# Softmax attention with 64-wide heads: values as the stationary operand, normalising before the transpose, four passes in one block

## The chip, the cores and the metric

One Trainium2 chip, one core. The time is the device time of one launch in microseconds. Every number below comes from the profile and the trace of the kernel as it was, or from its timed runs.

## What is computed

The program is a hybrid network on x of shape (8, 256, 128): eight residual layers, each `x = x + f(layernorm(x))`. The third, the only one that is changed, is this attention with 16 heads of width 64:

```python
qkv = (x @ w_qkv).reshape(b, n, 3, 16, 64)
q, k, v = ...                       # each b, head, n, 64
sim = einsum('bhid,bhjd->bhij', q * 64**-0.5, k)
attn = softmax(sim, axis=-1)
out = einsum('bhij,bhjd->bhid', attn, v)
return out.reshape(b, n, 1024) @ w_out
```

## The kernel before

The 8 sequences of 256 tokens are worked on as 4 **passes** of 512 tokens (2 sequences each). The residual `k.x` and all weights stay in SBUF, with features on the partitions and tokens along the free dimension. A layer is one block in which each engine runs its own instruction list in order; semaphores tie the lists together. Here `attend(wide_attention)` opens one block for each pass, so nothing of one pass overlaps the next.

**Head of a pass.** `norm_tensor`, `norm_scalar` and `norm_vector` (L193 to L221) compute the layer norm in two halves of 256 tokens, with filler matmuls of `keep_clock` (L189) between them. TensorE then makes the values of all heads, 8 matmuls of 512 columns (L1164), copied to `va` by ScalarE (L1255) and VectorE (L1299); `va` has a 65th column of ones for each head (L1287). Mixed in are the first three projections.

**Slots.** The attention runs over 16 slots i = (g, b): pair of heads g of 8, sequence b of 2. A slot has four 256x256 maps as (head m, half of the queries t). The steps, each engine in its own order:

- *project*: q (L1152, even n) or k (L1155, odd n) of a pair, 512 columns, into bank 7, three slots ahead. ScalarE rounds it to a high part (L1243, L1249), VectorE takes the low part (`low_part`, L1292) from the same bank. The next projection waits for the low part.
- *scores*: three products of parts (`cut_product`, L515 to L517) for each of the four maps, 12 matmuls of 64 rows and 256 columns, head 0 first, then head 1 (rows 64 to 127), into banks 0/1 or 2/3.
- *max*: one VectorE reduce over two banks (L1306).
- *probs*: four ScalarE exponentials with the maximum as bias, into `pin` (L1266).
- *turn*: eight TensorE transposes (L1191) into banks 4 and 5, copied to `pt` by ScalarE (bank 4, L1275) and by VectorE (bank 5, L1313).
- *weigh*: `pt` is the stationary operand and `va` streams, 8 products of 65 columns, each in two records (L1204), so that column 65 holds the sum of a row. VectorE inverts the sums (L1319) and scales the output into `on` (L1320).

In a turn of the loop, VectorE does: max(i), copy of pt(i-1), low_part(i+3), inverse and scaling of slot i-2. ScalarE does: the exponentials of slot i, the high part i+3, the copy of pt(i-1). TensorE does: scores(i), project(i+3), turn(i-1), weigh(i-2). GpSimd does nothing in this layer.

**Tail of a pass.** `on` has tokens on the partitions and is transposed back, 4 transposes for each of the 8 pairs (L1222), copied to `ot` (L1280, L1327), multiplied with `wout` (L1228, L1231), and added to the residual (L1329).

A matmul of plain float32 shows as two records; operands typed fp32r (the parts of q and k) as one.

The change also calls four helpers that other layers use: `prepare_tensor`, `prepare_scalar` and `prepare_gpsimd` (L523 to L550, the layer norm over 512 tokens, with the last product on GpSimd) and `keep_clock`.

## Time and profile before

| what | value |
|---|---|
| timed runs, median of 3 | 2230.11 us (2229.96 to 2239.77) |
| the profiled execution, its time | 2238.06 us |
| its span | 2236.3 us |
| granted TensorE clock over the span | 0.958 |
| TensorE matmul busy over the span | 88% |
| VectorE, ScalarE, GpSimd busy over the span | 72%, 40%, 26% |
| this layer (four passes) | from 339.6 to 788.1 us |

In a row of the timeline, the first number is the start in us and the second how long the group lasts; `xN` is the number of instructions merged in the row; in brackets stands how long the engine had been idle before and what released it. `PE` rows are matmuls, `PEld` rows weight loads. Ends of matmul rows are modelled. In a row of stretches, each engine has its busy time in us and the number of its instructions. The granted clock is 1.00 at 2.4 GHz and 0.50 at 1.2 GHz.

### The profile page before, as it was taken

How to read it: one execution, taken by the hardware profiler on the slowest of the kernel's cores; microseconds unless marked ns; L12 is line 12 of the kernel's file. 1: busy time of each engine (PE TensorE's matmuls, PEld its weight loads, DVE VectorE, ACT ScalarE, POOL GpSimd, SP SyncE). 2: the span in 40 equal slices, each digit the busy share in tenths (PEclk: the TensorE clock that was granted, in tenths of full speed). 3: DMA queues.
4: the chain of work that ended last, by engine and by line, in shares of the span. 5: the costliest groups of instructions: out<-in, count | busy, mean ns of one | idle time of the engine just before them, and what ended most of it. 6: DMA issues, size and time to landing. Idle time of an engine off the chain costs nothing. (4 is left out here: it accounts for less than half of the span.)

```text
span 2236.3 us, 25436 instructions
## 1 busy us (share of the span) xinstructions
PE 1957.4 (88%) x8468; PEld 1145.9 (51%) x8468; DVE 1621.3 (72%) x3008; ACT 894.2 (40%) x1871; POOL 582.8 (26%) x497
## 2 busy tenths in 40 slices
PE   5779999999999989989888789987888887888998
PEld 2235656868686855556666545542222232324555
DVE  4867884545555558865655578867999999996887
ACT  2115544444444444434544523334444354333322
POOL 3842320000000022221011000005767777670000
PEclk9979999999999989999999999998999999999999
DMA  5000000000000000010000000000000000000000
GB/s 220 1 0 1 1 1 1 1 1 1 1 1 1 1 1 1 1 38 1 1 1 1 1 1 1 1 0 15 0 15 1 15 1 15 1 0 0 1 0 19
DMA packets 9633, 20.20 MB, mean 9 GB/s; under 512 B 1056, under 2 KB 8224, under 8 KB 8608
## 3 DMA queue, kind: packets, MB, share of 16 engines
q1 hardware_dynamic: 9504, 18.59, 2.5%
q8 instruction: 68, 1.11, 0.2%
q14 instruction: 61, 0.50, 0.1%
HBM read 14.39 MB, written 1.05 MB: 7 GB/s over the span
## 5 line engine op out<-in xcount | busy, mean ns | idle before, releaser
L1771 POOL TENSOR_TENSOR ssm_hc<-ssm_h,ssm_cm 128x512 f32<-128x512 f32 x256 | 334.7, 1309 | 135.0 <-DVE ssm_h L1854 135.0
L1854 DVE TENSOR_TENSOR_SCAN ssm_h<-banks,ssm_dbx 128x512 f32<-128x512 f32 x256 | 309.8, 1211 | 2.3 <-DVE ssm_dbx L1846 2.3
L515 PE MATMUL banks<-ffn_x_high,up_high 128*128 128x512 f32 x544 | 289.7, 532 | 5.8 <-ACT ffn_s1g L990 2.7
L1655 PE MATMUL banks<-ssm_hc,const 128*128 128x512 f32 x512 | 266.0, 600 | 12.3 <-DVE ssm_gated L1829 9.3
L550 POOL TENSOR_TENSOR x_norm<-x_centred,x_square 128x512 f32<-128x512 f32 x24 | 35.5, 1481 | 919.5 <-ACT x_square L545 919.0
L1746 ACT ACTIVATE banks<-banks,a_neg 128x510 f32<-128x510 f32 x256 | 167.2, 659 | 242.5 <-PE banks L1642 241.6
L516 PE MATMUL banks<-ffn_x_low,up_high 128*128 128x512 f32 x544 | 219.1, 403 | 0.0
L517 PE MATMUL banks<-ffn_x_high,up_low 128*128 128x512 f32 x544 | 218.7, 402 | 0.0
L1465 ACT ACTIVATE ffn_th<-banks 128x512 f32<-128x512 f32 (+1 forms) x136 | 81.4, 598 | 274.7 <-PE banks L517 225.6
L1846 DVE TENSOR_TENSOR ssm_dbx<-banks,ssm_bm 128x512 f32<-128x512 f32 x256 | 170.9, 668 | 19.4 <-PE banks L1645 18.7
L1642 PE MATMUL banks<-ssm_packed,half 96*128 96x510 bf16 x256 | 101.3, 396 | 73.2 <-DVE ssm_h L1854 66.1
L1415 PE MATMUL banks<-ffn_a,weights 128*128 128x512 f32 (+1 forms) x272 | 143.7, 609 | 22.7 <-DVE ffn_a L1505 21.9
L1266 ACT ACTIVATE wide_pin2p<-banks,wide_low2p 128x256 f32<-128x256 f32 x256 | 100.5, 475 | 151.2 <-DVE wide_low2p L1306 151.2
L1642 PEld LDWEIGHTS banks<-ssm_packed,half 96*128 96x128 bf16 x256 | 24.9, 97 | 261.4 <-DVE ssm_h L1854 235.8
L456 ACT ACTIVATE rot_pin4p<-rot_pin4p,rot_low4p 128x128 f32<-128x128 f32 (+1 forms) x256 | 113.1, 443 | 99.1 <-DVE rot_low4p L491 99.1
L515 PEld LDWEIGHTS banks<-ffn_x_high,up_high 128*128 128x128 f32 x544 | 104.7, 192 | 87.1 <-issue 39.4
L1487 DVE SCALAR_TENSOR_TENSOR ffn_p<-ffn_th,banks 128x512 f32<-128x512 f32 (+1 forms) x136 | 93.2, 686 | 66.4 <-ACT ffn_th L1465 65.6
L516 PEld LDWEIGHTS banks<-ffn_x_low,up_high 128*128 128x128 f32 x544 | 105.0, 193 | 54.5 <-issue 38.9
L1655 PEld LDWEIGHTS banks<-ssm_hc,const 128*128 128x128 f32 x512 | 97.9, 193 | 56.2 <-POOL ssm_hc L1771 20.7
L1204 PE MATMUL banks<-wide_va2p,wide_pt2p 128*128 128x65 f32 x1024 | 123.6, 274 | 3.3 <-DVE wide_on2p L1320 3.3
L1204 PEld LDWEIGHTS banks<-wide_va2p,wide_pt2p 128*128 128x128 f32 x1024 | 121.0, 194 | 3.7 <-issue 3.7
L491 DVE CUSTOM_DVE_ANT_0 rot_pin4p<-banks,const 128x128 f32<-128x128 f32 (+1 forms) x256 | 75.9, 354 | 58.4 <-PE banks L386 58.4
(258 smaller groups left out, 3863.9 us busy)
## 6 DMA issues: line engine op xcount, KB each, us to landing
ssm_packed<-ssm_parts SPq DMA_DIRECT2D x48, 64.0 KB, 2.0
up_whole<-in_up SPq DMA_DIRECT2D x1, 2304.0 KB, 16.2
weights<-in_weights SPq DMA_DIRECT2D x1, 2048.0 KB, 21.4
up_whole<-in_up SPq DMA_DIRECT2D x1, 2048.0 KB, 8.1
const<-in_const SPq DMA_DIRECT2D x1, 1426.5 KB, 6.4
half<-in_half SPq DMA_DIRECT2D x1, 1408.0 KB, 9.7
weights<-in_weights SPq DMA_DIRECT2D x1, 1168.0 KB, 23.9
weights<-in_weights SPq DMA_DIRECT2D x1, 1152.0 KB, 11.2
```

The costliest lines, as they stand in the source:

```text
L456: ins = act.activation(pin[:, i % 2, m, cols], pin[:, i % 2, m, cols], ACT.Exp, bias=low[:, i % 2, 2 * m + t:2 * m + t + 1], scale=-1.0, a ...
L515: pe.matmul(out, w_high, x_high, start=True, stop=False)
L516: pe.matmul(out, w_high, x_low, start=False, stop=False)
L517: return pe.matmul(out, w_low, x_high, start=False, stop=True)
L1204: ins = pe.matmul(out[:, t, m, :], pt[:, i % 2, m, key * L + t * P:key * L + (t + 1) * P], va[:, 2 * b + key, 2 * g + m, :], start=(key == ...
L1415: pe.matmul(k.bank[5][:], w("sd" if n == 0 else f"d{n - 1}")[0:rows, :], a[0:rows, g % 2, :], start=(n == 0), stop=(n == N - 1)).then_inc( ...
L1642: pe.matmul(two(k.bank[DELTA[i % AHEAD]])[:, :, 1:], pick, two(packed[0:96, p % 2, 0, g, :])[:, :, 1:], start=True, stop=True) \
L1655: pe.matmul(k.bank[5][:], k.c("hot")[:, P - row:2 * P - row], hc[:, i % HOLD, :], start=(i % NP == 0), stop=(i % NP == NP - 1)).then_inc(s ...
L1746: act.activation(spot_i, spot_i, ACT.Exp, scale=k.a_neg[:, i % NP:i % NP + 1]).then_inc(s["da"], 1)
L1771: pool.tensor_tensor(hc[:, i % HOLD, :], h[:, i % HOLD, :], cm[:, i // NP % 2, :], ALU.mult) \
L1846: dve.tensor_tensor(dbx[:, i % AHEAD, :], k.bank[DELTA_X[i % AHEAD]][:], bm[:, i // NP % 2, :], ALU.mult) \
L1854: dve.tensor_tensor_scan(h[:, n % HOLD, :], k.bank[DELTA[n % AHEAD]][:], dbx[:, n % AHEAD, :], 0.0, ALU.mult, ALU.add).then_inc(s["h"], 1)
```

## The change

`wide_attention` becomes one block for all 4 passes: 64 slots in one loop (i = 0 to 63, 16 for each pass; `at_slot` is i modulo 16), and two more turns to drain it.

- *weigh*: `va` (64 columns for a head) is the stationary operand and `pt` streams 256 columns: 4 products, the two heads of a pair in different halves of the output partitions of bank 6. The output is born with features on the partitions. ScalarE copies it to `ot` every second slot. The ones column, `on`, the scaling by VectorE and the 32 transposes of each pass's tail go.
- *normalising*: the four exponentials give their row sums (`accum_out`), VectorE inverts them (`invert`), GpSimd multiplies `pin` by them in place (4 instructions of 256 columns), and only then comes *turn*. `pin` has 3 buffers instead of 2.
- *scores*: the same 12 matmuls, but head 0 and head 1 alternate.
- *copies*: VectorE does both copies of `pt`; ScalarE does neither.
- *values*: of the 8 value products of a pass, 4 run in slots 11 to 14 of the pass before (for the first pass in the head) and 4 in slots 3 to 6 of the pass itself, all through bank 7.
- *norm* of the next pass: in slots 7 and 8, also through bank 7.
- *output*: 8 matmuls with `wout` into bank 6, in turns i = 18, 34 and 50, and after the loop.

In a turn of the new loop VectorE does: copies of pt(i-2), invert(i-1), max(i), low_part(i+3), then a values copy or the residual. ScalarE does: exponentials of slot i, high(i+3), norm, the `ot` copy. TensorE does: scores(i), project(i+3), weigh(i-2) or output, norm or values, turn(i-1).

The diff (removed lines are left out, since they stand in the kernel above):

```diff
+def wide_attention(k, tag):
...
+    G, HP = 2, H // 2
+    NS = HP * NB
+    ALL = PASSES * NS
+    RING = 3
+    s = k.semaphores("wide", ["proj", "high", "low", "v", "v_in", "scores", "max", "probs", "rden", "scaled", "turned",
+                              "pt", "pv", "ot", "y", "done"] + PREP)
...
+    pair_of = lambda i: (i // NS, i % NS // NB, i % NB)
...
+        va = sb("va", [P, NT, H, DB])
+        pin = sb("pin", [P, RING, 2, T])
         pt = sb("pt", [P, 2, 2, T])
...
+        low, den, rden = sb("low", [P, RING, 4]), sb("den", [P, RING, 4]), sb("rden", [P, RING, 4])
+        ot = sb("ot", [P, HP, T])
...
+            issued = {"v": 0, "proj": 0, "centre": 0, "var": 0}
+            def norm(p, n):
+                if p >= 1:
+                    pe.wait_ge(s["low"], issued["proj"])
+                    pe.wait_ge(s["v_in"], issued["v"])
+                prepare_tensor(k, pe, s, p, n)
+                issued[("centre", "var")[n]] = p + 1
+            def project(n):
+                p, pair = n // NS, n // 2
+                pe.wait_ge(s["n_out"], p + 1)
+                pe.wait_ge(s["n_copy"], issued["centre"])
+                pe.wait_ge(s["n_ln"], issued["var"])
+                if n >= 1:
+                    pe.wait_ge(s["low"], n)
+                    pe.wait_ge(s["v_in"], issued["v"])
+                pe.matmul(k.bank[7][:], wcol(n % 2 * HP + pair % HP), k.xn[:, p % 2, :], start=True, stop=True) \
+                    .then_inc(s["proj"], 1)
+                issued["proj"] = n + 1
+            def values(c, bank):
+                p, half, j = c // 8, c % 8 // 4, c % 4
+                pe.wait_ge(s["n_out"], p + 1)
+                if bank == 7:
+                    pe.wait_ge(s["low"], issued["proj"])
+                    pe.wait_ge(s["v_in"], issued["v"])
                 first = at + (2 * H * DB) + half * 512
...
+                pe.matmul(k.bank[bank][:], k.xn[:, p % 2, j * P:(j + 1) * P], k.weights[G][:, first:first + 512],
                           start=True, stop=True).then_inc(s["v"], 1)
+                issued["v"] = c + 1
             def scores(i):
...
+                p, g, b = pair_of(i)
+                pe.wait_ge(s["low"], 2 * (i // 2) + 2)
                 if i >= 2:
                     pe.wait_ge(s["probs"], i - 1)
                 else:
...
+                    pe.wait_ge(s["v_in"], 4)
+                r = i // 2 % 2
+                for t in range(2):
+                    for n, (one, other) in enumerate(((0, 0), (0, 1), (1, 0))):
+                        for m in range(2):
+                            rows = slice(64 * m, 64 * m + 64)
+                            ins = pe.matmul(k.bank[2 * (i % 2) + m][:, t * L:(t + 1) * L],
+                                            q[one][rows, r, b * L + t * P:b * L + (t + 1) * P],
+                                            kk[other][rows, r, b * L:(b + 1) * L], start=(n == 0), stop=(n == 2))
                 ins.then_inc(s["scores"], 1)
             def turn(i):
...
+                pe.wait_ge(s["scaled"], i + 1)
                 if i >= 1:
...
+                    pe.wait_ge(s["pt"], i)
                 for m in range(2):
                     for key in range(2):
                         for t in range(2):
                             ins = pe.transpose(k.bank[4 + m][:, key * L + t * P:key * L + (t + 1) * P],
...
+                                               pin[:, i % RING, m, t * L + key * P:t * L + (key + 1) * P], k.c("ident"))
                 ins.then_inc(s["turned"], 1)
             def weigh(i):
...
+                p, g, b = pair_of(i)
+                pe.wait_ge(s["pt"], i + 1)
+                pe.wait_ge(s["v_in"], 8 * p + 4 * (g // 4) + 4)
+                if b == 0 and i >= 2:
+                    pe.wait_ge(s["ot"], i // 2)
+                if i % NS == 0 and p >= 1:
+                    pe.wait_ge(s["done"], p)
+                for key in range(2):
+                    for m in range(2):
+                        ins = pe.matmul(k.bank[6][64 * m:64 * m + 64, b * L:(b + 1) * L], va[:, 2 * b + key, 2 * g + m, :],
+                                        pt[:, i % 2, m, key * L:(key + 1) * L], start=(key == 0), stop=(key == 1))
                 ins.then_inc(s["pv"], 1)
...
+            def output(p):
+                pe.wait_ge(s["ot"], HP * (p + 1))
+                for g in range(HP):
+                    ins = pe.matmul(k.bank[6][:], k.w(G, "wout")[:, g * P:(g + 1) * P], ot[:, g, :],
+                                    start=(g == 0), stop=(g == HP - 1))
+                ins.then_inc(s["y"], 1)
+            norm(0, 0)
+            keep_clock(k, pe, WARM["first"], bank=5)
+            norm(0, 1)
+            keep_clock(k, pe, WARM["first"], bank=5)
+            project(0)
...
+            for i in range(ALL + 2):
+                p, at_slot = i // NS, i % NS
+                if i < ALL:
                     scores(i)
...
+                if i + 3 < ALL:
+                    project(i + 3)
+                edge = i >= NS + 2 and (i - 2) % NS == 0
+                if edge:
+                    output(p - 1)
+                elif i >= 2:
+                    weigh(i - 2)
+                if at_slot == 7 and p + 1 < PASSES:
+                    norm(p + 1, 0)
+                if at_slot == 8 and p + 1 < PASSES:
+                    norm(p + 1, 1)
+                if 11 <= at_slot < 15 and p + 1 < PASSES:
+                    values(8 * (p + 1) + at_slot - 11, 7)
+                if 3 <= at_slot < 7 and p < PASSES:
+                    values(8 * p + 4 + at_slot - 3, 7)
+                if 1 <= i <= ALL:
                     turn(i - 1)
...
+                if edge:
                     weigh(i - 2)
...
+            output(PASSES - 1)
             keep_clock(k, pe, WARM["residual"], bank=3)
...
+            def high(n):
+                part, r = (q, kk)[n % 2], n // 2 % 2
+                act.wait_ge(s["proj"], n + 1)
+                if n >= 4:
+                    act.wait_ge(s["scores"], 2 * (n // 2) - 2)
+                act.activation(part[0][:, r, :], k.bank[7][:], ACT.Copy,
+                               scale=float(DB) ** -0.5 if n % 2 == 0 else 1.0).then_inc(s["high"], 1)
+            prepare_scalar(k, act, s, 0, 0)
+            prepare_scalar(k, act, s, 0, 1)
+            for n in range(3):
+                high(n)
+            for i in range(ALL + 2):
+                p, at_slot = i // NS, i % NS
+                if i < ALL:
                     act.wait_ge(s["max"], i + 1)
...
+                    if i >= RING:
+                        act.wait_ge(s["turned"], i - RING + 1)
                     for m in range(2):
                         for t in range(2):
...
+                            cols, n = slice(t * L, (t + 1) * L), 2 * m + t
+                            ins = act.activation(pin[:, i % RING, m, cols], k.bank[2 * (i % 2) + m][:, cols], ACT.Exp,
+                                                 bias=low[:, i % RING, n:n + 1],
+                                                 accum_out=den[:, i % RING, n:n + 1])
                     ins.then_inc(s["probs"], 1)
...
+                if i + 3 < ALL:
+                    high(i + 3)
+                if at_slot == 7 and p + 1 < PASSES:
+                    prepare_scalar(k, act, s, p + 1, 0)
+                if at_slot == 8 and p + 1 < PASSES:
+                    prepare_scalar(k, act, s, p + 1, 1)
+                if i >= 2 and i % 2 == 1:
+                    pair = (i - 2) // 2
+                    act.wait_ge(s["pv"], i - 1)
+                    if pair >= HP:
+                        act.wait_ge(s["y"], pair // HP)
+                    act.activation(ot[:, pair % HP, :], k.bank[6][:], ACT.Copy).then_inc(s["ot"], 1)
+        @block.gpsimd
+        def _(pool):
+            prepare_gpsimd(k, pool, s, 0)
+            for i in range(ALL):
+                pool.wait_ge(s["rden"], i + 1)
+                for m in range(2):
+                    for t in range(2):
+                        n, part = 2 * m + t, pin[:, i % RING, m, t * L:(t + 1) * L]
+                        ins = pool.tensor_scalar(part, part, rden[:, i % RING, n:n + 1], 1.0, ALU.mult, ALU.mult)
+                ins.then_inc(s["scaled"], 1)
+                if i % NS == 8 and i // NS + 1 < PASSES:
+                    prepare_gpsimd(k, pool, s, i // NS + 1)
         @block.vector
         def _(dve):
...
             dve.wait_ge(k.loaded, 16)
...
+            def low_part(n):
+                (high, low), scale = ((q, float(DB) ** -0.5), (kk, 1.0))[n % 2]
+                r = n // 2 % 2
+                dve.wait_ge(s["high"], n + 1)
+                dve.scalar_tensor_tensor(low[:, r, :], k.bank[7][:], scale, high[:, r, :].bitcast(F32),
+                                         ALU.mult, ALU.subtract).then_inc(s["low"], 1)
+            def values(c, bank):
+                p, half, j = c // 8, c % 8 // 4, c % 4
+                dve.wait_ge(s["v"], c + 1)
+                if p >= 1:
+                    dve.wait_ge(s["pv"], NS * (p - 1) + 8 * (half + 1))
+                dve.tensor_copy(va[:, j, 8 * half:8 * half + 8, :], k.bank[bank].rearrange("p (h e) -> p h e", e=DB)) \
+                    .then_inc(s["v_in"], 1)
+            def residual(p):
+                dve.wait_ge(s["y"], p + 1)
+                dve.tensor_tensor(k.x[:, p, :], k.x[:, p, :], k.bank[6][:], ALU.add).then_inc(s["done"], 1)
+            def invert(i):
+                dve.wait_ge(s["probs"], i + 1)
+                dve.reciprocal(rden[:, i % RING, :], den[:, i % RING, :]).then_inc(s["rden"], 1)
+            low_part(0)
+            for j in range(NT):
+                values(j, j)
+            low_part(1)
+            low_part(2)
+            for i in range(ALL + 2):
+                p, at_slot = i // NS, i % NS
+                if i >= 2:
+                    dve.wait_ge(s["turned"], i - 1)
+                    if i >= 4:
+                        dve.wait_ge(s["pv"], i - 3)
+                    dve.tensor_copy(pt[:, i % 2, 0, :], k.bank[4][:])
+                    dve.tensor_copy(pt[:, i % 2, 1, :], k.bank[5][:]).then_inc(s["pt"], 1)
+                if 1 <= i <= ALL:
+                    invert(i - 1)
+                if i < ALL:
                     dve.wait_ge(s["scores"], i + 1)
...
+                    dve.tensor_reduce(low[:, i % RING, :],
                                       k.banks[:, 2 * (i % 2):2 * (i % 2) + 2, :].rearrange("p m (t c) -> p (m t) c", c=L),
                                       AX_X, ALU.max, negate=True).then_inc(s["max"], 1)
...
+                if i + 3 < ALL:
+                    low_part(i + 3)
+                if 11 <= at_slot < 15 and p + 1 < PASSES:
+                    values(8 * (p + 1) + at_slot - 11, 7)
+                if 3 <= at_slot < 7 and p < PASSES:
+                    values(8 * p + 4 + at_slot - 3, 7)
+                if i >= NS + 2 and (i - 2) % NS == 0 and i < ALL + 2:
+                    residual(p - 1)
+            residual(PASSES - 1)
```

## Rows read from the trace of the kernel before

**Rows 1.** The page: the span, and part 1, busy time of each engine.

```profile
span 2236.3 us, 25436 instructions
PE 1957.4 (88%) x8468; PEld 1145.9 (51%) x8468; DVE 1621.3 (72%) x3008; ACT 894.2 (40%) x1871; POOL 582.8 (26%) x497
```

**Rows 2.** Stretches (PE, PEld, DVE, ACT, POOL, clock): the layer; one pass's slots.

```profile
339.60:788.10 448.50, 424.21 (x2760) 325.04 (x2760) 228.44 (x368) 193.84 (x440) 0.00 (x0) 0.95 0.00 1
...
357.60:431.20 73.60, 71.77 (x550) 61.05 (x550) 45.35 (x70) 38.05 (x91) 0.00 (x0) 0.98 0.00 1
```

**Rows 3.** The timeline of one steady slot of the second pass, 498.4 to 503.6 us.

```profile
498.15 1.13 PE L1155 MATMUL banks<-x_norm,weights 128*128 128x512 f32 x2
...
498.31 1.23 DVE L1306 TENSOR_REDUCE wide_low2p<-banks 128x4 f32<-128x1024 f32 x1 [0.33 <-PE banks L517]
...
499.11 1.04 PE L1191 MATMUL banks<-const,wide_pin2p 128*128 128x128 f32 x8
...
499.57 1.57 ACT L1266 ACTIVATE wide_pin2p<-banks,wide_low2p 128x256 f32<-128x256 f32 x4 [2.37 <-DVE wide_low2p L1306]
...
499.98 1.90 PE L1204 MATMUL banks<-wide_va2p,wide_pt2p 128*128 128x65 f32 x16
...
501.01 0.62 ACT L1249 ACTIVATE wide_k_high2p<-banks 128x512 fp32r<-128x512 f32 x1
...
501.66 0.69 DVE L1292 SCALAR_TENSOR_TENSOR wide_k_low2p<-banks,wide_k_high2p 128x512 fp32r<-128x512 f32 x1 [0.78 <-ACT wide_k_high2p L1249]
...
501.81 0.38 PE L515 MATMUL banks<-wide_k_high2p,wide_q_high2p 64*128 64x256 f32 x1
...
502.27 0.17 DVE L1319 RECIPROCAL wide_rden2p<-banks 128x4 f32<-128x4 f32 x1
...
502.48 0.42 DVE L1320 TENSOR_TENSOR wide_on2p<-banks,wide_rden2p 128x256 f32<-128x256 f32 x1
...
502.85 0.28 PE L517 MATMUL banks<-wide_k_high2p,wide_q_low2p 64*128 64x256 f32 x1
...
503.06 1.12 PE L1152 MATMUL banks<-x_norm,weights 128*128 128x512 f32 x2
503.22 1.23 DVE L1306 TENSOR_REDUCE wide_low2p<-banks 128x4 f32<-128x1024 f32 x1 [0.32 <-PE banks L517]
```

**Rows 4.** The timeline of VectorE in the first two slots of the first pass.

```profile
357.62 1.23 DVE L1306 TENSOR_REDUCE wide_low2p<-banks 128x4 f32<-128x1024 f32 x1 [1.48 <-PE banks L517]
...
361.58 1.22 DVE L1306 TENSOR_REDUCE wide_low2p<-banks 128x4 f32<-128x1024 f32 x1
```

**Rows 5.** The timeline of ScalarE in the other attention: exponentials with row sums.

```profile
1041.10 0.49 ACT L456 ACTIVATE rot_pin4p<-rot_pin4p,rot_low4p 128x256 f32<-128x256 f32 x1
1041.50 0.19 ACT L456 ACTIVATION_READ_ACCUMULATOR rot_pin4p<-rot_pin4p,rot_low4p 128x1 f32 x1
1041.59 0.39 ACT L456 ACTIVATE rot_pin4p<-rot_pin4p,rot_low4p 128x128 f32<-128x128 f32 x1
```

**Rows 6.** The timeline of VectorE there: two copies out of PSUM, back to back.

```profile
1040.58 1.02 DVE L501 COPY rot_pt4p<-banks 128x384 f32<-128x384 f32 x2
```

**Rows 7.** The timeline of TensorE in the first head: four value products back to back.

```profile
351.82 3.60 PE L1164 MATMUL banks<-weights,x_norm 128*128 128x512 f32 x8
```

**Rows 8.** Groups of GpSimd by form: count, busy us and mean ns of one, idle before.

```profile
L1044 POOL TENSOR_SCALAR ffn_hl<-ffn_hl 128x512 f32<-128x512 f32 x72 | 44.4, 617 | 16.5 <-DVE ffn_hl L1061 12.0
L550 POOL TENSOR_TENSOR x_norm<-x_centred,x_square 128x512 f32<-128x512 f32 x24 | 35.5, 1481 | 919.5 <-ACT x_square L545 919.0
```

**Rows 9.** Two adjoining stretches (columns as rows 2), then TensorE's timeline there.

```profile
358.90:362.30 3.40, 1.57 (x14) 1.13 (x13) 1.33 (x2) 2.04 (x5) 0.00 (x0) 1.00 0.00 0
362.30:365.70 3.40, 3.40 (x15) 2.45 (x15) 1.22 (x3) 2.65 (x6) 0.00 (x0) 0.50 0.00 0
...
361.72 1.51 PE L1152 MATMUL banks<-x_norm,weights 128*128 128x512 f32 x2 [1.83 <-DVE wide_k_low2p L1292]
363.02 1.91 PE L1191 MATMUL banks<-const,wide_pin2p 128*128 128x128 f32 x8
```

More of the change, by code:

```diff
@@ L1145, in _ @@
             pe.wait_ge(k.w_loaded[G], 16)
-            norm_tensor(k, pe, s, p)
-            def project(g, which):
-                if which == 0:
-                    if g >= 1:
-                        pe.wait_ge(s["k_low"], g)
-                    pe.matmul(k.bank[7][:], wcol(g), k.xn[:, 0, :], start=True, stop=True).then_inc(s["q"], 1)
-                else:
-                    pe.wait_ge(s["q_low"], g + 1)
-                    pe.matmul(k.bank[7][:], wcol(HP + g), k.xn[:, 0, :], start=True, stop=True).then_inc(s["k"], 1)
@@ L1157, in _ @@
-            for n in range(2 * NT):
-                j, half = n // 2, n % 2
-                if n in (0, 2, 4):
-                    project(n // 4, n // 2 % 2)
-                if n >= 6:
-                    pe.wait_ge(s["v_act" if n % 2 == 0 else "v_dve"], (n - 6) // 2 + 1)
+            issued = {"v": 0, "proj": 0, "centre": 0, "var": 0}
[5 more added lines that the diff above has]
+                issued[("centre", "var")[n]] = p + 1
@@ L1282, in _ @@
         @block.vector
         def _(dve):
-            link = chained(dve, s["dve"])
             dve.wait_ge(k.loaded, 16)
-            norm_vector(k, dve, s)
-            link(dve.memset(va[:, :, :, DB:DB + 1], 1.0))
-            def low_part(g, which):
-                (high, low), scale = ((q, float(DB) ** -0.5), (kk, 1.0))[which]
-                dve.wait_ge(s["qc" if which == 0 else "kc"], g + 1)
-                dve.scalar_tensor_tensor(low[:, g % 2, :], k.bank[7][:], scale, high[:, g % 2, :].bitcast(F32),
-                                         ALU.mult, ALU.subtract).then_inc(s["q_low" if which == 0 else "k_low"], 1)
@@ new lines, in invert @@
+            def invert(i):
+                dve.wait_ge(s["probs"], i + 1)
+                dve.reciprocal(rden[:, i % RING, :], den[:, i % RING, :]).then_inc(s["rden"], 1)
+            low_part(0)
+            for j in range(NT):
+                values(j, j)
+            low_part(1)
[11 more added lines that the diff above has]
+                if i < ALL:
```

133 lines of the change are left out of this document (4 added, 129 removed).

## The prediction

> **What bounds the kernel now.** The page gives TensorE 88% of the span [rows 1], but that is an average over eight layers. The stretches say that this layer takes 448.5 us of it, with VectorE busy for half and ScalarE for 43% of that time [rows 2]. The profiled execution took 2238.06 us, 8 us over the median of 2230.11; I sum against the profile and move the result down by 8.
>
> The timeline of one steady slot shows the limit. From reduce to reduce it takes 4.91 us (498.31 to 503.22) [rows 3]. TensorE is full in it: project from 498.15, turn from 499.11, weigh from 499.98, scores from 501.81, the next project at 503.06, so 0.96 + 0.87 + 1.83 + 1.25 = 4.91. The reduce waited for it, but for 0.32 us only. Read the same rows for the other chain: reduce start to exponentials 1.26, exponentials to high part 1.44, high to low part 0.65, low part to inverse 0.61, inverse to scaling 0.21, scaling 0.42, together 4.59, then the 0.32. **This loop through VectorE and ScalarE is only 0.3 us shorter than TensorE's slot.** Each step waits for the one before: the low part needs the high part, and ScalarE makes that only after the slot's exponentials. The first slot of a pass, with nothing to copy or scale, confirms it: 357.62 to 361.58 is 3.96 = 1.26 + 1.44 + 0.65 + 0.61 [rows 4]. The copy of pt(i-1) costs nothing today, because it lies in VectorE's gap beside the exponentials.
>
> **The change, part by part.** Times are counted from the start of a slot's reduce.
>
> *The plain slot.* VectorE's new order is max(i), low_part(i+3), two copies of pt(i-1), invert(i), max(i+1). ScalarE still makes high(i+3) after the exponentials of slot i. So the loop stays and grows:
> - reduce to exponentials: 1.26 [rows 3];
> - four exponentials, now with row sums. Without sums the pitch is 1.44/4 = 0.36. With a sum, start to start is 1041.59 - 1041.10 = 0.49, of which the read takes the end [rows 5]. So 1.96. Its bounds are 1.44 (sums free) and 2.2 (each read's full 0.19 added); I take 1.96, the same shape;
> - high to low part 0.65, low part to the first copy 0.61 [rows 3];
> - two copies of 512 columns: in pairs, two of 384 take 1.02 [rows 6], a pitch of 0.47; for 512 columns the pitch after a 0.69 us instruction is the 0.61 of the low part [rows 3]. So 1.22, bounds 0.94 and 1.38. They are now on the path, since they come behind the low part;
> - inverse to reduce 0.21.
>
> Sum 1.26 + 1.96 + 0.65 + 0.61 + 1.22 + 0.21 = **5.91 us**, against 4.91. With the bounds it is 5.1 to 6.3. What goes (scaling 0.42, TensorE's 0.32) is less than what comes.
>
> *What hides beside it.* TensorE needs 0.96 for project and 0.87 for turn. Scores: 12 matmuls start within 1.04 us [rows 3]; alternating heads may bring it to 0.7, or leave 1.25. Weigh: 4 products of 256 columns, each half of a 512 product, whose pitch is 3.60/4 = 0.9 less the tail, 0.86 [rows 7]: 1.7 if they run one by one, 0.9 if the two halves of the array work at once. So 3.4 to 4.8 of 5.91: TensorE's relief is hidden. If the loop went, TensorE's 4.8 would be next. GpSimd scales after the inverse and before turn. A one-source instruction of 512 columns takes 617 ns, a product of two tensors 1481 [rows 8]. Four of 256 columns cost 1.4 (half of 0.69) to 3.0 (half of the slower one), and I take 1.7, as the first is the same kind. The cover: turn(i-1) must end before the copies at 4.48 and takes 1.07, so GpSimd has until 3.3. ScalarE loses its pt copy (0.6 a slot) and gets the ot copy (0.3 a slot): both beside VectorE's turn.
>
> *The slots with values or norm.* The value product sits between weigh and turn in TensorE's order, and bank 7 makes it wait for low_part(i+3). With L the start of that low part: its end 0.69, product at L + 0.75, turn(i-1) at L + 1.71 (a 512 product to the next, 0.96 [rows 3]), copies of pt(i-1) at L + 2.78. A plain slot has them at L + 0.61. So +2.17 us. VectorE's values copy is done in between (L + 2.6). The norm's matmuls in slots 7 and 8 stand at the same place: the same 2.17, while Square, Copy, Ln, Exp on ScalarE end before the next exponentials, and GpSimd's product follows scaled(8). Count: 8 value slots in each of three passes and 4 in the last are 28, norm slots 6: 34 x 2.17 = **73.8 us**.
>
> *The clock.* In those slots TensorE stands still from the end of weigh (about 1.1) to L + 0.75 = 4.62, 2.5 to 3.5 us. Today the pause of 1.83 us before 361.72, with another just ahead of it, was followed by a stretch at 0.50 of the clock (362.3 to 365.7), while the steady slots hold 0.98 [rows 2, 9]. At the lower level eight transposes took 1.91 instead of 1.04 us [rows 9, 3], and a product 0.9 more. Where the half clock falls on product and turn, the copies come 0.9 + 0.9 later; I count 1.1 on average for 34 slots: **37 us**. Bounds 0 and 1.8 each, 0 to 61. The Trainium skill (TensorE: Matmul & The Clock Gate, HAM oscillation) says that TensorE's pauses between groups of matmuls make the clock fall back in every turn of a loop; the trace agrees where such a pause lies. By it the sum holds these 37 us, without it they are gone.
>
> *The edges.* In turns 18, 34 and 50 the output (8 x 0.86 = 6.9 us, starting 0.3 before the reduce) stands ahead of turn and weigh; residual and the copies of pt follow at about 7.7, weigh 1.1, scores 0.9, the next reduce near 10.1: 4.2 over a plain slot, x3 = 12.6.
>
> *Head and tail.* Head: norm with 512 columns, GpSimd's product, three projections with their parts in series, four value copies between: about 18 us to the first reduce, as the 18.0 today (339.6 to 357.62). Tail from the last reduce: exponentials 3.3, inverse 0.2, scaling 1.7, turn 1.1, copies 1.3, weigh 1.1, ot 0.7, output 7.1, residual 0.7 are 17.2, and 2 for a low clock. The last two intervals have no low part: 2 x 2.3 = 4.6 less.
>
> **Sum:** 18 + 63 x 5.91 (372.3) - 4.6 + 73.8 + 37 + 12.6 + 19.2 = 528.3 us for the layer, against 448.5: +80. Profile 2318, median **2310 us**, 3.6% slower. Gone are three heads and tails (about 33 us each, 112 for a pass less 16 slots), and the longer slots eat them.
>
> **Rivals.**
> 1. *The clock holds.* Transposes and products may be close enough. For it: the pause between weigh and product is short if weigh runs one by one. Against: rows 9. The 37 and the tail's 2 go: 2271.
> 2. *The pipeline pays (the other sign).* The slot keeps its 4.91, and values and norm fall into TensorE's gaps, because VectorE's two copies again run beside the exponentials. For it: VectorE and ScalarE are busy for only half the time, and three heads and tails go. Then 18 + 63 x 4.91 + 12.6 + 17.2 = 357, 91 less: 2139; with the +2.17 slots it is 431 and 2213. It decides below 5.2 us for a slot with the clock holding. Against it is the order of the two lists: the copies stand behind the low part, and the low part behind the exponentials.
> 3. *GpSimd becomes the bound.* A scaling with a per-partition factor is in no row. At 1.3 us each (the whole time of the two-tensor form at its fastest use) four take 5.2, past the 3.3 that are covered: +1.9 for some 29 plain slots, +55: 2365. The Trainium skill (GPSIMD Engine Reference, Key points) names contention with VectorE where VectorE has two SBUF inputs or uses two ports; VectorE reads PSUM in nearly all of this loop, so by that page it would not arise, and no run here shows it yet.
> 4. *The clock falls in plain slots too*, where TensorE works only 3.4 to 4.8 of 5.91 us. Then a slot needs 7 us or so for a part of the time: 2370 and more.
>
> **How the numbers follow.** The forecast has 0.50, the first rival 0.17, the second 0.13 (mostly faster, its end near the loop's lower bound gives 2213 to 2240), GpSimd 0.10, the low clock everywhere 0.05, anything else 0.05. The forecast's own terms reach from 2310 - 37 - 30 (clock, sums) to 2310 + 24 + 25. The range of 8 in 10 is 2240 to 2365: it holds the forecast, the first rival and GpSimd's nearer half, and leaves out the second rival and the worst clock. A measurement of this kernel can tell about 0.5%, 11 us. Faster 0.14, same 0.06, slower 0.80.
>
> **What would show it.** The new trace should have: reduce to reduce near 5.9 us in slots 9, 10, 15, 16, with the wait before low_part ended by ScalarE's high part; 8 to 9.5 us in slots 3 to 8 and 11 to 14, with the copies of pt waiting for turn; exponentials with sums 0.49 apart; one scaling near 0.4 us; a granted clock of 0.50 for stretches in those slots, some 0.8 to 0.9 over the layer; TensorE's share of this layer's time down. I am wrong if a plain slot takes 5.2 us or less, if the value slots are no longer than plain ones, or if the layer lasts less than 448 us.

## The result, and the profile after

The changed kernel takes **2289.53 us** (median of 4 runs, 2283.32 to 2292.71) against 2232.64 us of the kernel before (4 runs on the same chip, 2229.96 to 2239.77). The ratio is 1.0247, 95% interval 1.0222 to 1.0271: slower. Forecast were 2310 us in a range of 2240 to 2365, and slower. The profiled execution took 2288.20 us. Its page, span and busy time, answers to [rows 1]:

```profile
span 2286.4 us, 24533 instructions
PE 1893.7 (83%) x7783; PEld 1027.4 (45%) x7783; DVE 1620.4 (71%) x2996; ACT 881.2 (39%) x2055; POOL 705.9 (31%) x757
```

TensorE has 64 us less work, VectorE and ScalarE as much as before, GpSimd 123 us more, and the program takes 50 us longer. So no engine became full: the time went into waits. The stretches of the new kernel, with the columns of [rows 2]: the whole layer, one plain slot, the tail, then two adjoining pieces, the first with the value product of one slot and the transposes behind it, the second with what follows.

```profile
336.30:833.00 496.70, 360.35 (x2075) 206.34 (x2075) 227.52 (x356) 180.70 (x624) 123.22 (x260) 0.92 0.00 1
363.14:368.72 5.58, 4.93 (x32) 2.56 (x32) 3.08 (x7) 2.43 (x9) 1.85 (x4) 1.00 0.00 0
811.50:833.00 21.50, 15.94 (x59) 7.42 (x59) 4.57 (x9) 3.02 (x10) 3.69 (x8) 0.84 0.00 0
374.00:377.40 3.40, 3.40 (x22) 2.42 (x20) 1.30 (x3) 0.00 (x0) 0.00 (x0) 0.64 0.02 5
377.40:382.00 4.60, 2.33 (x16) 0.83 (x12) 2.11 (x5) 2.42 (x9) 1.85 (x4) 1.00 0.00 0
```

The layer takes 496.7 us instead of 448.5: 48.2 of the 50.1 us that the span grew by. Its mean granted clock fell from 0.95 to 0.92, and the fourth line shows where: the mean is 0.64 over the value product and the transposes behind it, after which it is 1.00 again.

**A plain slot**, from reduce to reduce (363.14 to 368.72), in the timeline. It answers to [rows 3]:

```profile
363.14 1.20 DVE L1375 TENSOR_REDUCE wide_low<-banks 128x4 f32<-128x1024 f32 x1
363.32 1.85 POOL L1324 TENSOR_SCALAR wide_pin<-wide_pin,wide_rden 128x256 f32<-128x256 f32 x4 [3.71 <-DVE wide_rden L1356]
...
364.05 1.08 PE L1227 MATMUL banks<-wide_pt,wide_va 128*64 128x256 f32 x8
364.38 0.47 ACT L1299 ACTIVATE wide_pin<-banks,wide_low 128x256 f32<-128x256 f32 x1 [3.15 <-DVE wide_low L1375]
364.75 0.19 ACT L1299 ACTIVATION_READ_ACCUMULATOR wide_pin<-banks,wide_low 128x1 f32 x1
364.84 0.47 ACT L1299 ACTIVATE wide_pin<-banks,wide_low 128x256 f32<-128x256 f32 x1
...
365.23 1.09 PE L1213 MATMUL banks<-const,wide_pin 128*128 128x128 f32 x8
...
366.19 0.61 ACT L1283 ACTIVATE wide_k_high<-banks 128x512 fp32r<-128x512 f32 x1
...
366.83 0.69 DVE L1338 SCALAR_TENSOR_TENSOR wide_k_low<-banks,wide_k_high 128x512 fp32r<-128x512 f32 x1 [2.50 <-ACT wide_k_high L1283]
...
367.44 0.68 DVE L1369 COPY wide_pt<-banks 128x512 f32<-128x512 f32 x1
...
368.04 0.68 DVE L1370 COPY wide_pt<-banks 128x512 f32<-128x512 f32 x1
368.64 0.17 DVE L1356 RECIPROCAL wide_rden<-wide_den 128x4 f32<-128x4 f32 x1
368.72 1.19 DVE L1375 TENSOR_REDUCE wide_low<-banks 128x4 f32<-128x1024 f32 x1
```

Follow the loop: reduce to exponentials 1.24, four exponentials with sums 4 x 0.45 (364.38 to 366.19) = 1.81, high to low part 0.64, low part to copy 0.61, copy 0.60, copy 0.60, inverse 0.08; sum 5.58. Nothing in it waits for TensorE. The brackets name the one wait that matters: VectorE stands for 2.50 us and is released by ScalarE's high part. The transposes (365.23) end before the low part begins, so the copies could have run in that gap, and don't, because they stand behind the low part in VectorE's list.

**A slot with a value product**, the one from 368.72 to 378.08 (its rows from the low part on):

```profile
372.40 0.69 DVE L1338 SCALAR_TENSOR_TENSOR wide_q_low<-banks,wide_q_high 128x512 fp32r<-128x512 f32 x1 [2.49 <-ACT wide_q_high L1283]
373.20 2.04 PE L1185 MATMUL banks<-weights,x_norm 128*128 128x512 f32 x2 [3.30 <-issue]
375.03 1.72 PE L1213 MATMUL banks<-const,wide_pin 128*128 128x128 f32 x8
375.28 0.69 DVE L1347 COPY wide_va<-banks 128x512 f32<-128x512 f32 x1 [2.18 <-PE banks L1185]
376.79 0.69 DVE L1369 COPY wide_pt<-banks 128x512 f32<-128x512 f32 x1 [0.82 <-PE banks L1213]
```

TensorE stood still for 3.30 us, then does the value product at 1.2 GHz (the granted clock is 0.50 from 373.20 to 375.03) and the transposes partly so (0.61 from there to 376.80), and the copies of `pt` start 4.39 us after the low part instead of 0.61. Of the 34 long slots (28 with a value product, 6 with the norm) 16 take 7.75 to 7.81 us and 18 take 8.5 to 9.9. The sum is 286.9 us, 22.4 us over 34 x 7.78.

**The balance of the layer**: head 16.9 (to the reduce at 353.18), 26 plain intervals 141.7 (5.57 each; the first 4.39 and the last two, which have no low part, 4.50), long slots 286.9, three edges of 9.93 each 29.8, tail 21.5 from the last reduce at 811.53; together 496.7 us.

### The profile page after: what moved, and what is told of

Read it like the earlier page. It is cut to its first block and busy times, and to the rows that moved or that the text cites. A ratio compares the mean times of both kernels' runs of the same rounds, so it can differ in the third digit from the quotient of the medians.

```text
span 2286.4 us, 24533 instructions
## 1 busy us (share of the span) xinstructions
PE 1893.7 (83%) x7783; PEld 1027.4 (45%) x7783; DVE 1620.4 (71%) x2996; ACT 881.2 (39%) x2055; POOL 705.9 (31%) x757
## 3 DMA queue, kind: packets, MB, share of 16 engines
q8 instruction: 63, 1.03, 0.2%
## 5 line engine op out<-in xcount | busy, mean ns | idle before, releaser
L1324 POOL TENSOR_SCALAR wide_pin<-wide_pin,wide_rden 128x256 f32<-128x256 f32 x256 | 118.2, 483 | 353.5 <-DVE wide_rden L1356 353.5
L1299 ACT ACTIVATE wide_pin<-banks,wide_low 128x256 f32<-128x256 f32 x256 | 118.0, 473 | 274.9 <-DVE wide_low L1375 274.9
L550 POOL TENSOR_TENSOR x_norm<-x_centred,x_square 128x512 f32<-128x512 f32 x28 | 40.6, 1449 | 492.2 <-ACT x_square L545 491.7
L1041 POOL TENSOR_SCALAR ffn_hg<-ffn_hg 128x512 f32<-128x512 f32 x72 | 44.3, 616 | 240.1 <-DVE ffn_hg L1061 240.1
```

Source lines behind the costliest of these rows:

```text
L1299: ins = act.activation(pin[:, i % RING, m, cols], k.bank[2 * (i % 2) + m][:, cols], ACT.Exp, bias=low[:, i % RING, n:n + 1], accum_out=den ...
L1324: ins = pool.tensor_scalar(part, part, rden[:, i % RING, n:n + 1], 1.0, ALU.mult, ALU.mult)
```

## The experiments

Every variant starts from the changed kernel. Below, "plain", "long" and "edge" are the distances from reduce to reduce in slots that have nothing beside them, a value product or norm, or the output. Loop is from the first reduce of the layer to the last. The changed kernel has 5.57, 8.44 on average (7.78 at full clock), 9.93 and 458.4 us.

The loop is the finer measure. The layers ahead of this one are the same in all these kernels, and yet this layer starts anywhere between 335.1 and 341.7 us in the profiled executions, and the kernel before had medians from 2230.8 to 2237.4 us in five series of runs. A difference of 6 or 7 us between two totals therefore says little by itself.

**1. The high part ahead of the exponentials.** One line of ScalarE's list is moved.

```diff
             for i in range(ALL + 2):
                 p, at_slot = i // NS, i % NS
+                if i + 3 < ALL:
+                    high(i + 3)
                 if i < ALL:
                     act.wait_ge(s["max"], i + 1)
...
-                if i + 3 < ALL:
-                    high(i + 3)
```

> One edit to the changed kernel: in ScalarE's turn the high part i+3 stands ahead of the exponentials of slot i, not behind them. The theory of the loop (exponentials, high part, low part, two copies, inverse, reduce in series): the low part moves into VectorE's gap beside the exponentials, the loop is cut, and what is left is inverse, scaling, turn, copies, which the last two slots of the profile show as 4.50 us. Plain slots 5.57 to 4.5, slots with values or norm 8.4 to 5.4, total about 130 us less: 2157. The theory that TensorE's pauses and low clock are the cost: no more than the 22 us of the low clock, 2265 or above. The theory that GpSimd's scaling is the cost: no change, 2290.

Measured: 2164.30 us (2161.18 to 2172.51), ratio to the kernel before 0.969 (0.9662 to 0.9719). Plain 4.49, long 5.39, edge 10.4, loop 332.9, 125.4 less than that of the changed kernel. Its timeline of a plain slot:

```profile
434.00 0.17 DVE L1356 RECIPROCAL wide_rden<-wide_den 128x4 f32<-128x4 f32 x1
434.09 1.19 DVE L1375 TENSOR_REDUCE wide_low<-banks 128x4 f32<-128x1024 f32 x1
434.26 1.84 POOL L1324 TENSOR_SCALAR wide_pin<-wide_pin,wide_rden 128x256 f32<-128x256 f32 x4 [3.55 <-DVE wide_rden L1356]
...
435.39 0.69 DVE L1338 SCALAR_TENSOR_TENSOR wide_q_low<-banks,wide_q_high 128x512 fp32r<-128x512 f32 x1
...
436.15 1.09 PE L1213 MATMUL banks<-const,wide_pin 128*128 128x128 f32 x8 [0.42 <-POOL wide_pin L1324]
...
437.28 0.69 DVE L1369 COPY wide_pt<-banks 128x512 f32<-128x512 f32 x1 [1.20 <-PE banks L1213]
437.89 0.68 DVE L1370 COPY wide_pt<-banks 128x512 f32<-128x512 f32 x1
438.49 0.17 DVE L1356 RECIPROCAL wide_rden<-wide_den 128x4 f32<-128x4 f32 x1
```

The low part now follows the reduce with no wait. The new loop is another one: inverse to scaling 0.26, four scalings 1.89, transposes to the first copy 1.13, two copies 1.21; 434.00 to 438.49 is 4.49. The chain that the prediction had put in the way of the rewrite was in the way; without it the rewrite beats the kernel before by 3%.

**2. Fillers for the clock.** Ten matmuls that nobody waits for (`keep_clock` on bank 5) ahead of the value products and the norm's matmuls in the slots.

```diff
+                if (3 <= at_slot < 7 or (p + 1 < PASSES and (at_slot in (7, 8) or 11 <= at_slot < 15))) and p < PASSES:
+                    keep_clock(k, pe, 10, bank=5)
                 if at_slot == 7 and p + 1 < PASSES:
                     norm(p + 1, 0)
```

> One edit: in the 34 slots with values or norm, ten filler matmuls (bank 5, 512 columns, bf16, about 2.2 us) stand in TensorE's pause ahead of the value product. Theory: the pause brings the half clock, which costs 22 us over the 34 slots (8.44 us on average against 7.78 at the full clock); with fillers the granted clock stays near 1.00 in these slots, all of them take 7.8, total 2268. Rival: the fillers delay the product or the clock falls all the same: 2285 or more.

Measured: 2268.21 us (2267.34 to 2268.47), ratio 1.0148 (1.0123 to 1.0174). Loop 435.3, 23.1 us less. The stretch from the start of the layer to the last reduce, in the filled kernel:

```profile
340.40:792.60 452.20, 389.54 (x2332) 208.17 (x2356) 221.50 (x350) 177.39 (x614) 118.87 (x252) 1.00 0.00 1
```

Its clock is 1.00, against 0.93 over the same part of the changed kernel (336.30 to 811.53). All 34 long slots take 7.74 to 7.80, and the others are what they were. So the half clock cost 22 us and no more, and a slot is 2.2 us longer with the clock at full speed: that part is order, not clock.

**3. ScalarE copies one bank again**, at the head of its turn; VectorE copies the other. TensorE waits for both.

```diff
+                if i >= 2:
+                    act.wait_ge(s["turned"], i - 1)
+                    if i >= 4:
+                        act.wait_ge(s["pv"], i - 3)
+                    act.activation(pt[:, i % 2, 0, :], k.bank[4][:], ACT.Copy).then_inc(s["pt_act"], 1)
                 if i < ALL:
                     act.wait_ge(s["max"], i + 1)
...
-                    dve.tensor_copy(pt[:, i % 2, 0, :], k.bank[4][:])
```

> Half of one part undone: ScalarE copies bank 4 into pt again, at the head of its turn, and VectorE copies bank 5 alone. Theory of the loop: one copy (0.60 us) leaves the chain in each of 63 slots, plain slots 5.57 to 4.97, total 38 less: 2252. Rival (ScalarE has no room, or the copies were hidden): no change, 2290.

Measured: 2254.85 us (2 runs, 2253.55 to 2256.15), ratio 1.009. Plain 4.97 (5.57 less one copy's 0.60), long at full clock 7.42, loop 432.2. The second copy was on the path at its full pitch in plain slots. In long ones only 0.36 came back: there the copies wait for the transposes. So the expectation was wrong in charging one copy to every slot: the loop is 26.2 us shorter, not 38, and that the total fell by 35 is luck, since the difference lies outside this loop.

**4. The transposes ahead of the value product and the norm** on TensorE; VectorE's copy of the values moves behind the next copies of `pt` (that part of the edit is left out below).

```diff
                 elif i >= 2:
                     weigh(i - 2)
+                if 1 <= i <= ALL:
+                    turn(i - 1)
                 if at_slot == 7 and p + 1 < PASSES:
                     norm(p + 1, 0)
...
-                if 1 <= i <= ALL:
-                    turn(i - 1)
                 if edge:
                     weigh(i - 2)
```

> Order alone: TensorE does turn ahead of the values or norm matmul, and VectorE's values copy stands behind the next copies of pt. Theory: the long slots are long because turn waits behind a product that waits for the low part. Then value slots fall from 8.4 to 6.3 and norm slots to 5.6, plain slots stay at 5.57, total 78 less: 2212. Rival: they are long by the low clock or by the value product's own work, so 0 to 25 less: 2265 to 2290.

Measured: 2227.22 us (8 runs, 2223.77 to 2232.69), ratio 0.9966 (0.9949 to 0.9983), about level with the kernel before. Plain 5.57, long 6.55, loop 396.7, 61.7 less than that of the changed kernel. It missed its number by 15 us, and the timeline says why:

```profile
379.50 0.69 DVE L1338 SCALAR_TENSOR_TENSOR wide_k_low<-banks,wide_k_high 128x512 fp32r<-128x512 f32 x1 [2.49 <-ACT wide_k_high L1283]
380.29 1.10 PE L1185 MATMUL banks<-weights,x_norm 128*128 128x512 f32 x2 [1.46 <-issue]
381.32 0.39 PE L1201 MATMUL banks<-wide_k_high,wide_q_high 64*128 64x256 f32 x2
...
382.34 1.23 DVE L1380 TENSOR_REDUCE wide_low<-banks 128x4 f32<-128x1024 f32 x1
```

The product still waits for the low part, and the scores stand behind it in TensorE's list: 0.79 + 1.03 + 1.02 = 2.84 from low part to reduce, 1 us more than the copies need. Only one of two things queued behind the product had been moved. The pause is now 1.46 us, and one long slot of 34 was above 6.56.

**5. Both orders together** (1 and 4).

> The two order edits together: high part ahead of the exponentials, turn ahead of values and norm, values copy behind the copies of pt. Theory: plain slots 4.5 (inverse, scaling, turn, copies), value slots 4.8, where TensorE's own work (4.6 us) is nearly the bound: total about 150 less, 2137, below the kernel before (2232). Rival: once the loop is cut TensorE is the bound in value slots and the second edit brings nothing over the first.

Measured: 2158.31 us (2154.28 to 2163.55), ratio 0.9667 (0.9636 to 0.9698). Plain 4.50, long 5.2, loop 324.2. The intervals of 1 and 5 overlap; the loop is 8.7 us shorter. The low part is early now, so the product no longer waits for it, and moving the transposes buys 0.2 a slot. The expectation (long 4.8, total 2137) fell short by 21 us. In the trace the projection now waits for VectorE's copy of the values (released at 385.90 by the copy that began at 385.08), and that copy stands behind both copies of `pt`. From projection to projection it is 5.20: weigh after 1.03, transposes 1.01, first copy 1.13, second 0.61, values copy 0.60, projection 0.82.

**6. GpSimd works twice.** Four more scalings of a spare tile ahead of the signal.

```diff
+                for m in range(2):
+                    for t in range(2):
+                        part = spare[:, m, t * L:(t + 1) * L]
+                        ins = pool.tensor_scalar(part, part, rden[:, i % RING, 2 * m + t:2 * m + t + 1], 1.0, ALU.mult, ALU.mult)
                 ins.then_inc(s["scaled"], 1)
```

> GpSimd's work doubled: four more scalings of the same shape on a spare tile in each slot, ahead of the signal to turn (3.7 us instead of 1.85). Theory of the loop: the scaling is covered up to some 3.0 us; turn then starts at 3.9 and ends at 5.0 where the copies stood at 4.3, so plain slots take 0.8 more (26 x 0.8 = 21) and the long ones nothing: 2311. Rival (GpSimd's scaling is on the path): 1.85 more in every slot, +117: 2405.

Measured: 2313.17 us (2 runs, 2312.18 and 2314.16), ratio 1.0367. Plain 6.0 to 6.3 (eight between 6.6 and 7.5), long 7.8 at full clock as before, loop 477.8, 19.4 more. Twice GpSimd's work costs 24 us where the doubled work is 64 x 1.85 = 118. The loop of experiment 1 with 1.85 more is 6.3, and from inverse to inverse the plain slots show it (778.29 to 784.59), also where the reduces stand only 6.0 apart because late scores had held up the first of them. Hence at one helping of work GpSimd's loop, 4.49, stood 1.1 us below the 5.57 and was hidden.

**7. The high part first, and ScalarE's copy** (1 and 3).

> Both edits to ScalarE's turn together: the high part ahead of the exponentials and ScalarE's copy of bank 4 at the head. What is left of a plain slot after the first edit is 4.49 us: inverse, scaling, turn, two copies. With one copy in that chain: 3.9, where TensorE's own work (scores 0.8, project 1.0, weigh 1.1, turn 1.0) is 3.9 too. Slots with values or norm 5.39 to 4.8. Total 30 to 38 us less than 2164: 2130. Rival (ScalarE, with copy, high part, four exponentials and the ot copy, has become the bound): plain slots stay at 4.4, 2160.

Measured: 2146.97 us (2143.09 to 2147.71), ratio 0.9607 (0.9577 to 0.9638). Plain 4.00, long 5.39, edge 10.8, loop 321.0. Plain slots behaved as expected, long ones did not move at all, and so the total missed its number by 17 us. Its rows from the low part of one long slot to that of the next show why:

```profile
372.68 0.69 DVE L1345 SCALAR_TENSOR_TENSOR wide_k_low<-banks,wide_k_high 128x512 fp32r<-128x512 f32 x1 [0.46 <-ACT wide_k_high L1285]
...
373.48 1.10 PE L1185 MATMUL banks<-weights,x_norm 128*128 128x512 f32 x2 [0.45 <-issue]
...
374.41 1.04 PE L1214 MATMUL banks<-const,wide_pin 128*128 128x128 f32 x8
...
375.38 0.39 PE L1201 MATMUL banks<-wide_k_high,wide_q_high 64*128 64x256 f32 x2
...
376.28 1.12 PE L1173 MATMUL banks<-x_norm,weights 128*128 128x512 f32 x2
...
377.44 0.60 ACT L1285 ACTIVATE wide_q_high<-banks 128x512 fp32r<-128x512 f32 x1 [1.36 <-PE banks L1173]
...
378.08 0.69 DVE L1345 SCALAR_TENSOR_TENSOR wide_q_low<-banks,wide_q_high 128x512 fp32r<-128x512 f32 x1 [0.46 <-ACT wide_q_high L1285]
```

This is a third loop, in which no copy of `pt` stands: low part to product 0.80, transposes 0.93, scores 0.97, projection 0.90, high part 1.16, low part 0.64, together 5.40. Bank 7 ties it: the product waits for the low part, and the next projection, whose low part is next, stands behind product, transposes and scores in TensorE's list. Putting the transposes ahead of the product takes them out of it.

**8. The heads one after the other in scores**, as before the change.

```diff
-                for t in range(2):
-                    for n, (one, other) in enumerate(((0, 0), (0, 1), (1, 0))):
-                        for m in range(2):
+                for m in range(2):
+                    for t in range(2):
+                        for n, (one, other) in enumerate(((0, 0), (0, 1), (1, 0))):
```

> One part of the change undone: scores go through head 0 and then head 1, as before, not by turns. Theory: the alternation saves TensorE some 0.4 us a slot (12 matmuls in 0.7 us instead of 1.04 between first and last start), but that lies beside the loop in plain slots, so the total stays: 2290, within 7. Rival (TensorE is on the path): 0.35 x 63 more, 2312.

Measured: 2295.63 us (2290.30 to 2302.24), ratio 1.028 (1.0236 to 1.0325): its interval overlaps with the changed kernel's. Plain 5.57 as before, edges 10.27, where scores are on the path and undoing costs 0.34. The loop is 465.6, 7.2 longer: 1.0 of it in the edges and 4.7 in the 18 long slots at the low clock, which take 9.28 on average instead of 9.02. Taking turns is worth little while the loop through ScalarE rules.

**9. Exponentials without row sums** (`den` is set to 1 once instead).

```diff
-                                                 bias=low[:, i % RING, n:n + 1],
-                                                 accum_out=den[:, i % RING, n:n + 1])
+                                                 bias=low[:, i % RING, n:n + 1])
```

> The exponentials give no row sums; the factors are a constant 1, so the normalising is left out of the result, while inverse, scaling and all waits stay. Theory: the exponentials are on the path, with a pitch of 0.36 instead of 0.45, so 0.36 less a slot in all 63: plain slots 5.57 to 5.2, total 23 less: 2267. Rival (sums are hidden): 2290.

Measured: 2265.15 us (2 runs, 2261.59 and 2268.72), ratio 1.014. Plain 5.20. Its ScalarE in one slot:

```profile
366.40 1.57 ACT L1299 ACTIVATE wide_pin<-banks,wide_low 128x256 f32<-128x256 f32 x4 [1.95 <-DVE wide_low L1375]
367.84 0.61 ACT L1283 ACTIVATE wide_q_high<-banks 128x512 fp32r<-128x512 f32 x1
```

1.44 for four instead of 1.81: a sum costs 0.09 us each, and in plain slots and in long ones at full clock (7.41) all of it was on the path. Not in all 63, as expected: the edges (9.93) and the last two (4.49) stay. The loop is 428.6, 29.8 shorter, more than the sums alone, because 12 long slots instead of 18 met the low clock.

**10. All three moves** (1, 3 and 4).

> All three moves together: the high part ahead of the exponentials, ScalarE's copy of one bank, and the turn ahead of the values and norm on TensorE, with VectorE's values copy behind the next copy of pt. Theory: the long slots of the kernel with the first two moves stand at 5.39 us because the turn waits there behind the value product on TensorE; with the turn ahead of it they fall to the sum of TensorE's work, about 4.9 to 5.0 us, while plain slots stay at 4.0 (TensorE full): 34 x 0.45 = 15 us less than 2147, so 2132 us. Rival: the long slots are bound by something that this order does not touch (the wait of the value product for the low part, the bank that it shares with the projection), as the second order brought only 6 us beside the first move: then they stay at 5.2 to 5.4 us and the time is 2141 to 2147 us.

Measured: **2128.72 us** (2124.64 to 2130.96), ratio 0.9519 (0.9481 to 0.9557), the fastest of all. Plain 4.00 to 4.1, long 4.87 (the norm's second 5.21), edge 10.8, loop 304.8. A slot with the norm, from its projection to the next, and then a plain one:

```profile
394.69 1.10 PE L1173 MATMUL banks<-x_norm,weights 128*128 128x512 f32 x2 [0.31 <-issue]
395.71 1.08 PE L1229 MATMUL banks<-wide_pt,wide_va 128*64 128x256 f32 x8
396.73 1.09 PE L1214 MATMUL banks<-const,wide_pin 128*128 128x128 f32 x8
397.66 1.02 PE L530 MATMUL banks<-x_square,const 128*128 128x512 f32 x2
398.61 0.39 PE L1201 MATMUL banks<-wide_k_high,wide_q_high 64*128 64x256 f32 x2
...
399.61 1.10 PE L1173 MATMUL banks<-x_norm,weights 128*128 128x512 f32 x2
400.65 1.08 PE L1229 MATMUL banks<-wide_pt,wide_va 128*64 128x256 f32 x8
401.67 1.09 PE L1214 MATMUL banks<-const,wide_pin 128*128 128x128 f32 x8
402.69 0.39 PE L1201 MATMUL banks<-wide_k_high,wide_q_high 64*128 64x256 f32 x2
...
403.60 0.70 PE L1173 MATMUL banks<-x_norm,weights 128*128 128x512 f32 x1
```

Now TensorE is full: project 1.04, weigh 1.02, turn 1.02, scores 0.91 are 3.99 us in a plain slot, and a long one adds 0.9 for its product. Against the 4.91 of [rows 3] weigh gave 0.81 and scores 0.34, and project and turn took back 0.23. The order that had brought 6 us beside experiment 1 (8.7 in the loop) brought 18 beside 7 (2146.97 to 2128.72, 16.3 in the loop): it takes the transposes out of the loop shown under experiment 7, and with one copy of `pt` gone from VectorE the values copy no longer holds up the projection, as it did in experiment 5.

## Why the prediction was right, and where it was off

**The loop.** The prediction said that high part, low part and both copies lie behind the exponentials in series, and that TensorE's relief is hidden. Experiments 1, 3 and 9 each take one link out and plain slots fall by 1.08, 0.60 and 0.37: one as far as the next loop, the others by the link's own pitch. That is shown. The two copies took 1.21, as the 1.22 of the sum; the last two slots, which have no low part, take 4.50 in the changed kernel itself. Its size was 0.34 us too high in each plain slot (5.91 against 5.57), some 21 us over 63 slots. Two terms were mis-sized. The exponentials with sums take 1.81 and not 1.96: their price was read from a row of another attention that reads SBUF [rows 5], where the pitch is 0.49; here, out of PSUM, it is 0.45 (whether the source is the reason, no run shows). And the inverse ahead of the reduce took 0.08 and not 0.21: the 0.21 was read where the next instruction, the scaling, needs the inverse, and the reduce does not. What would be next behind this loop was wrong too: not TensorE at 4.8 but inverse, scaling, turn and copies at 4.49, and then TensorE at 3.99 (experiments 1 and 10).

**The long slots.** Predicted +2.17 us for 34 of them, measured 2.20 (7.77 - 5.57 in experiment 2, where the clock holds). Experiment 4 moves the transposes and the slot falls to 6.55. The step was right in place, number and count.

**The clock.** Forecast were 37 us (1.1 for each of 34 slots), bounds 0 and 61; measured 22.4 by the slots, 23.1 in the loop of experiment 2. It was mis-sized by 15 us because it was charged to every long slot, and only 18 of 34 had it, at 1.2 on average. Before, the kernel had shown one such fall [rows 9], not how often it comes. The layer's clock was to be 0.8 to 0.9 and was 0.92. The Trainium skill (TensorE: Matmul & The Clock Gate, HAM oscillation) tells of a kernel whose TensorE waits between its groups of matmuls and whose clock falls back in every turn of the loop. Here it fell in about every second long slot, and filling the pauses brought it to 1.00.

**Head, edges, tail.** Head 16.9 against 18. Edges 4.36 over a plain slot against 4.2. The tail took 21.5 against 19.2: output 8.97 us for 16 records and the last weigh 1.97, both slowed by the low clock (mean 0.84), for which 2 had been set aside. The last two intervals were to be 2.3 us shorter each and are 1.1: without the low part GpSimd's loop of 4.49 is next, which the prediction had not worked out. In sum the layer was forecast at 528.3 and took 496.7: plain slots 21, clock 15, the head and the first interval 1 each less; last intervals 2.5, tail 2, long slots 1 more. The total was nearer than the layer, 2310 against 2289.5, and that was luck: of the 32 us too many, 8 were made up by moving the result down from the profiled execution to the median, 1 because the new profiled execution (2288.20) lies that much below its median and not above it, and 2 by the rest of the program, which took that much longer.

**GpSimd.** Four scalings take 1.85 us against the 1.7 taken, inside the cover of 3.3; rival 3 would have needed 5.2. Experiment 6 shows the cover by going through it. This group of the changed kernel, whose idle time is all spent waiting for the inverse, answers to [rows 8]:

```profile
L1324 POOL TENSOR_SCALAR wide_pin<-wide_pin,wide_rden 128x256 f32<-128x256 f32 x256 | 118.2, 483 | 353.5 <-DVE wide_rden L1356 353.5
```

**The other rivals.** Rival 1 (the clock holds) was half true. Rival 4 (the clock falls in plain slots too) did not come: 5.56 to 5.60 in all of them. Rival 2 (the pipeline pays) was false for the kernel as written, for the reason given against it, and true of the idea. That its 2139 us lie between experiments 7 and 10 is chance: it assumed 4.91 for every slot, where plain ones fall to 4.00 and long ones to 5.39 and 4.87, and put the edges at 4.2 over a plain slot, which are 6.8 over it in both.

**Where the expected gain went.** Three heads and tails and 0.92 us of TensorE's slot were saved. The first, about 100 us, was eaten by the long slots, which together take 97 us more than as many plain ones; the second never came to light, since the loop through the two vector engines was already at 4.59 of 4.91 and the change added 1 us to it. These gains are read from the traces: no run took back the single block or the new weigh alone.

## What to carry to other kernels

Before relieving the engine that is full, add up the next loop through the others: here it stood 0.3 us behind, and what the rewrite added to it decided the sign. In a software pipeline (several slots in work at once), try the work for three slots ahead in front of the work that waits for this slot: one line moved on ScalarE was worth 125 us, more than the rewrite's whole effect. The other way to break the same loop, VectorE's copies of `pt` ahead of its low part, was not run. An instruction in an in-order list costs all that is queued behind its wait: after moving one, ask what else stands behind it (experiment 4 left the scores there).

## What the runs showed of the hardware

- **Two 64-wide halves of TensorE's array run at once with plain float32.** The 8 records of weigh, of 256 columns each, take 1.02 us from the first to the next group at full clock. Eight records of 512 columns took 3.60 [rows 7], so one after another they would need 1.8, an estimate from those rows; no run put both heads into the same half. The Trainium skill (TensorE: Matmul & The Clock Gate, Part 3) speaks of packing small matmuls in this way; these rows agree.
- **A row sum in an exponential costs 0.09 us** of pitch for 256 columns out of PSUM (0.45 against 0.36), though the accumulator's read shows 0.19 to 0.21 as its own duration: most of it lies over its neighbours.
- **GpSimd's multiply by a factor of each partition is cheap:** 483 ns for 256 float32 columns, 0.46 apart, beside a VectorE that reads PSUM nearly all the time.
- **Project and turn grew** from 0.96 and 0.87 to 1.04 and 1.02 us although nothing in them changed: each now borders on matmuls of another shape (64 columns or 64 rows). That this is the cost of the switch is not shown: no run took the neighbour away.
